# A token chain moved into another attention, and a third exponent bank where an attention runs alone

**Profile.** How to read it: one execution, slowest core, us unless ns; L and a number is a source line. 1 busy time by engine, 2 the same in 40 slices (tenths; PEclk the granted TensorE clock), 3 DMA queues, 4 the chain that set the end, 5 groups by cost and what they waited for, 6 DMA issues and landing times.

```text
span 859.8 us, 17503 instructions
## 1 busy us (share of the span) xinstructions
PE 683.2 (79%) x6973; PEld 506.7 (59%) x6989; DVE 505.3 (59%) x1225; ACT 341.6 (40%) x773; POOL 136.2 (16%) x243
## 2 busy tenths in 40 slices
PE   6648986468899969877999878877998797875697
PEld 6326863245677647745776557645787476553376
DVE  0453425555635499765544588765544898653666
ACT  0223222445533335545543435445543442553431
POOL 5130014300102033000102132000112130001000
PEclk9956986569999889989999879989998999897799
DMA  9720003200000500000000000000000000000000
GB/s 186 145 37 1 2 1 61 39 2 2 2 2 2 100 2 1 11 5 2 2 2 1 2 0 1 11 5 2 2 2 2 1 1 13 2 2 1 1 1 13
DMA packets 23849, 14.36 MB, mean 17 GB/s; under 512 B 14426, under 2 KB 23642, under 8 KB 23770
## 3 DMA queue, kind: packets, MB, share of 16 engines
q1 hardware_dynamic: 16426, 10.86, 6.8%
q10 hardware_dynamic: 7344, 2.39, 1.5%
HBM read 12.16 MB, written 1.09 MB: 15 GB/s over the span
## 4 chain that ended last, share of the span: by engine, by line
PE 53%; DVE 21%; ACT 14%; issue 6%; ACTq 4%; POOL 2%; POOLq 0%; DVEq 0%
PE bank L685 7%; ACT pt L983 7%; PE bank L826 7%; PE bank L771 5%; DVE hid L1507 4%; PE bank L752 4%; PE bank L556 3%; PE bank L667 3%; PE bank L808 3%; PE bank L711 3%; PE bank L809 2%; PE bank L673 2%; PE bank L668 2%; DVE gsum L1497 2%; ACTq L885 2%
## 5 line engine op out<-in xcount | busy, mean ns | idle before, releaser
L1337 DVE TENSOR_REDUCE pmax<-bank 128x1 f32<-128x512 f32 (+14 forms) x252 | 134.3, 541 | 108.8 <-PE bank L714 63.2
L983 ACT ACTIVATE pt<-bank 128x512 f32<-128x512 f32 (+5 forms) x308 | 138.2, 482 | 111.9 <-PE bank L673 32.7
L808 PE MATMUL bank<-ht_m,wt_hi 128*128 128x384 bf16 (+3 forms) x264 | 90.7, 350 | 31.1 <-DVE hid L1507 30.7
L826 PE MATMUL bank<-w2s,hid 128*128 128x128 f32 (+4 forms) x792 | 105.7, 279 | 0.4 <-DVE hid L1507 0.4
L826 PEld LDWEIGHTS bank<-w2s,hid 128*128 128x128 f32 (+2 forms) x792 | 101.4, 190 | 5.8 <-DVE hid L1507 0.9
L1016 ACT ACTIVATE silu<-bank 128x384 f32<-128x384 f32 (+2 forms) x132 | 59.5, 463 | 100.3 <-PE bank L809 99.2
L685 PE MATMUL bank<-v,pt 128*128 128x65 f32 (+3 forms) x648 | 88.5, 281 | 5.7 <-ACT pt L983 5.7
L809 PE MATMUL bank<-ht_m,wt_lo 128*128 128x384 bf16 (+3 forms) x264 | 89.8, 347 | 0.0
L685 PEld LDWEIGHTS bank<-v,pt 128*128 128x128 f32 (+3 forms) x648 | 78.3, 187 | 15.3 <-issue 5.2
L1507 DVE TENSOR_TENSOR hid<-bank,silu 128x384 f32<-128x384 f32 (+2 forms) x132 | 65.9, 519 | 32.9 <-ACT silu L1016 32.1
L752 PE MATMUL bank<-fqm,fk 128*128 128x128 bf16 x576 | 60.5, 219 | 20.8 <-ACT pt L983 19.6
(11 more groups left out here) (242 smaller groups left out, 1279.2 us busy)
## 6 DMA issues: line engine op xcount, KB each, us to landing
xs<-in_x SPq DMA_DIRECT2D x8, 1024.0 KB, 11.5
hid<-in_w ACTq DMA_DIRECT2D x4, 320.0 KB
out_dram<-res SPq DMA_DIRECT2D x4, 192.0 KB, 2.3
pt<-bias_ext SPq DMA_DIRECT2D x1, 576.0 KB, 7.7
pt<-in_w ACTq DMA_DIRECT2D x1, 340.0 KB, 11.8
hid<-in_tok_w SPq DMA_DIRECT2D x1, 288.0 KB
out_dram<-res SPq DMA_DIRECT2D x4, 64.0 KB, 1.7
const<-in_const ACTq DMA_DIRECT2D x1, 212.5 KB, 3.0
```

What stands on the lines that cost most here:

```text
L808: nc.tensor.matmul(dst, wt(wt_hi, first + c, r), ht_m[:, a:z], start=True, stop=False)
L826: last = nc.tensor.matmul(dst[0:w, C * e0:C * (e0 + ne)], hid[0:r, t % 2, c, q0:q0 + w], w2s[0:r, C * blk:C * (blk + ne)], start=(c == 0), ...
L983: nc.scalar.activation(pt[0:kw, g % PT_RING, 0:m * w], bank[2 + g % 2][0:kw, 0:m * w], ACT.Exp, scale=scale_).then_inc(s_exp, 1)
L1337: nc.vector.tensor_reduce(parts[:, n:n + 1], bank[g % 2][0:w, 0:cols[1] - cols[0]], AX.X, ALU.max).then_inc(s_red, 1)
```

**Timings so far.**

- median of 3 runs: 859.53 us (859.25 to 860.37)
- profiled execution: 861.56 us, span 859.8 us, mean granted TensorE clock 0.886
- PE busy (matmul): 683.2 us, 79% of the span
- DVE busy: 505.3 us, 59%
- ACT busy: 341.6 us, 40%
- POOL busy: 136.2 us, 16%
- chain that ended last, by engine: PE 53%, DVE 21%, ACT 14%, issue 6%
- attention 1 of batch 0 alone, 71.4 to 123.0 us: PE busy 48.58, DVE 19.84, ACT 13.55 us; clock 0.90
- chain from it to attention 2 of batch 0, 123.0 to 164.8 us: PE busy 21.19, DVE 22.96, ACT 13.55 us; clock 0.58

**Task.**

```python
def reference(x, txt, ...):
    h = concat([rfft_patches(x) @ W.T, txt], axis=1)        # tokens, B x 1056 x 64
    h = h + attn1(_layernorm(h))                            # one head, full, with relative bias
    h = h + ffn(_layernorm(h))

def attn1(x):
    q, k, v = split(_layernorm(x) @ qkv_w + qkv_b)
    a = softmax(q @ k.T + rel_bias) * scale
    return _layernorm(a @ v @ proj_w + proj_b)

def ffn(x):
    q, k, v = rope(rmsnorm(x) @ wq.T, wk.T, wv.T)           # 4 heads of 16, 2 of keys and values
    x = x + softmax(causal(q @ k.T / 4)) @ v @ wo.T         # "attention 2"
    w = top2(softmax(rmsnorm(x) @ router.T))                # 8 experts, 170 hidden each
    return x + sum(w[e] * (silu(f @ w1[e].T) * (f @ w3[e].T)) @ w2[e].T)
```

**Modification.** The second half of a batch's token chain (TOK_TAIL: turn1, qkv1, split1, stack1) makes the queries and keys of attention 1 from the normalized tokens. For batch 1 it stood behind the whole chain that leads to batch 0's attention 2. It now stands inside the first 32 pieces of that attention; attention 1 of batch 1, which needs it, begins behind them. Exponent banks are chosen by exp_banks: three for attention 1 of batch 0 (bank 4 is the third) and for attention 2 of the last batch (bank 5), two elsewhere; the least recently used is taken, and waits follow from what last used it.

```diff
+TAIL_AT = [6, 12, 16, 20, 26, 32]
...
-ORDER += of_pass(-1, A1 + place(X_END + HEADS, (TOK_X + TOK_HEAD + TOK_TAIL, START_AT)))
+ORDER += of_pass(-1, A1 + place(X_END + HEADS, (TOK_X + TOK_HEAD, START_AT[:len(TOK_X + TOK_HEAD)])))
 for _b in range(B - 2):
-    ORDER += of_pass(_b, A12_TOK + place(MOE + MOE_END, (X_END + HEADS, X_AT), (TOK_HEAD + TOK_TAIL, NEXT_AT)))
+    ORDER += place(of_pass(_b, A12_TOK), (of_pass(-1, TOK_TAIL), TAIL_AT)) if _b == 0 else of_pass(_b, A12_TOK)
+    ORDER += of_pass(_b, place(MOE + MOE_END, (X_END + HEADS, X_AT), (TOK_HEAD + TOK_TAIL, NEXT_AT)))
...
-        up_in, down_in = [0] * 6, [0] * 6
+        up_in, down_in, exp_in = [0] * 6, [0] * 6, [0] * 6
+        self.exp_bank, self.exp_over = {}, {}
...
                 self.exp[s] = nk
-                self.after_up[s], up_in[2 + nk % 2] = up_in[2 + nk % 2], 0
+                k = min(exp_banks(kind, b), key=lambda k: exp_in[k])
+                self.exp_bank[nk], self.exp_over[s], exp_in[k] = k, exp_in[k], nk + 1
+                self.after_up[s], up_in[k] = up_in[k], 0
+                self.after_down[s], down_in[k] = down_in[k], 0
...
+def exp_banks(kind, b):
+
+
+    return (2, 3, 4) if kind == "E1" and b == 0 else (2, 3, 5) if kind == "E2" and b == B - 1 else (2, 3)
...
                 def exp_bank(*s):
 
-                    g = plan.exp[s]
-                    if g >= 2:
-                        pe.wait_ge(s_exp, g - 1)
+                    k = plan.exp_bank[plan.exp[s]]
+                    if plan.exp_over[s]:
+                        pe.wait_ge(s_exp, plan.exp_over[s])
                     if plan.after_up[s]:
                         pe.wait_ge(s_u, plan.after_up[s])
-                    return bank[2 + g % 2]
+                    if plan.after_down[s]:
+                        pe.wait_ge(s_res, plan.after_down[s])
+                    if k == 5:
+                        pe.wait_ge(s_ao1, NT * B)
+                    return bank[k]
...
-                    nc.scalar.activation(pt[0:kw, g % PT_RING, 0:m * w], bank[2 + g % 2][0:kw, 0:m * w], ACT.Exp,
+                    nc.scalar.activation(pt[0:kw, g % PT_RING, 0:m * w], bank[plan.exp_bank[g]][0:kw, 0:m * w], ACT.Exp,
```

**Forecast.** Latency was taken to bound the kernel in the stretch the moved steps leave. Gains of 8 (move), 3 (bank, last attention) and 0.5 us (bank, first) sum to 11.5, giving 848.0 us, range 843.0 to 854.0.

**After the run.** Run time went down by 0.93%.

The changed kernel took 851.70 us, the median of four executions (849.87 to 853.18), against 859.39 us for the kernel before (859.14 to 860.37). The ratio is 0.9907, with a 95% interval of 0.9887 to 0.9928, so the gain is 7.7 us. That lies inside the predicted range, and the time is 3.7 us above the predicted one.

A forecast was written before the change was run, and what follows sets the result against it.

The forecast's parts named there:

- Taking the chain out of the gap: Before batch 0's second attention: without batch 1's turn, projection, split and stack there, it starts about 13.7 us earlier.
- ACT has room for all of the 7.31 us: First 32 pieces of batch 0's second attention, 11.8 us: ScalarE, busy 2.34 us, can absorb its 7.31 us of moved work.
- 5.5 us of lengthening: Batch 0's second attention grows by 5.5 us from the moved steps, between 2 and 8 or so.
- 8 us net: Moving batch 1's steps into batch 0's second attention gains about 8 us after the lengthening there.
- the excess: First 32 pieces of batch 0's second attention: moved work exceeds slack, VectorE 5.14 against 3.3 us, TensorE 8.28 against 2.9.
- The third bank in the last attention: Last attention's long and short tiles: ScalarE runs exponents back to back, near 3.8 us off, of which 3 taken.
- the pace of two exponents: Last attention: two full exponents estimated at 0.98 us against 1.22 us now, so 0.24 us off each turn.
- The third bank in the first attention: First attention, where TensorE is already busy 48.6 of 51.6 us: a gain of 0.5 us.
- The strongest case against a gain: Moved steps hold TensorE's queue at half clock, stalls exceed 13.7 us by about 5, bank gives nothing: 864 us; slower 0.03.
- The sum: Whole kernel: 8 us from the move plus 3 and 0.5 from the third banks, 11.5 us gained.

**Why the prediction was right in its direction and 3.7 us too low in its time.**

**The main cause of the gain of 7.7 us: the last attention became 5.3 us shorter, as a third exponent bank lets ScalarE run without waiting its turn, and moving the token chain gave 3.2 us net, 13.5 taken away and 10.3 given back.** With the third bank in the last attention alone the kernel's ratio to the one before was 0.9936, and with the move alone 0.9956. In the traces attention 1 of batch 0 took 1.8 us more, and the three remaining stretches, in which nothing was meant to change, came out 1.9 us shorter together.

**The main cause of what is missing: ScalarE's part of the moved steps stands ahead of the exponents of attention 2's first full tile, where ScalarE is in the loop that sets the pace.** The move takes 13.5 us away ahead of batch 0's attention 2 and gives 10.3 back inside it: 3.5 before that attention's first full tile and 6.7 within it. With ScalarE's split and stack copies for batch 1 cut to one column, the tile took 7.71 us instead of 12.24, against 5.52 before the change: 4.5 of the 6.7 us go with ScalarE's copies, nearly all of the 4.8 by which the lengthening exceeded the 5.5 that were predicted. The other 2.2 us stay with TensorE's and VectorE's moved work. With the steps placed ahead of the tile it took 5.52 us, but the stretch ahead of it grew by 5.1 us, so by the traces that placement saved 1.8 us from the end of attention 1 on; the kernel took 848.25 instead of 851.70 us.

ScalarE's timeline of the kernel after, in that tile:

```profile
182.07 0.37 ACT L1010 COPY fqm<-bank 128x256 bf16<-128x256 bf16 x1 [0.40 <-PE bank L738]
182.34 0.68 ACT L950 CAST ql<-qkv 128x576 bf16<-128x576 f32 x1
182.91 0.67 ACT L951 CAST ka<-qkv 128x576 bf16<-128x576 f32 x1
183.48 0.67 ACT L952 CAST ka<-qkv 128x576 bf16<-128x576 f32 x1
184.05 0.62 ACT L953 COPY v<-qkv 128x512 f32<-128x512 f32 x1
184.57 0.24 ACT L954 COPY v<-qkv 32x64 f32<-32x64 f32 x1
184.72 1.80 ACT L999 ACTIVATE pt<-bank 128x512 f32<-128x512 f32 x3
```

The first exponents' scores were ready before 183.5, but five split copies stand between the copy of the queries and the exponents, 2.4 us. TensorE's timeline shows what that does to the queue behind:

```profile
185.44 0.38 PE L768 MATMUL bank<-fqm,fk 128*128 128x128 bf16 x4 [2.03 <-ACT pt L999]
185.66 0.74 PE L610 MATMUL bank<-identb,ql 128*128 128x128 bf16 x9
187.82 0.69 PE L610 MATMUL bank<-identb,ka 128*128 128x128 bf16 x5 [1.42 <-ACT qt L960]
```

It waits 2.03 us for an exponent's bank and then 1.42 us for a bank that ScalarE's stack copies must empty. After the first of these waits the granted clock falls to the lower level, 1.2 GHz, and stays there from about 186 to 193 us:

```profile
182.00:186.00 4.00, 1.81 (x25) 1.24 (x22) 2.82 (x5) 3.79 (x9) 0.00 (x0) 1.00 0.00 0
186.00:190.00 4.00, 2.58 (x22) 1.98 (x20) 1.23 (x3) 3.66 (x7) 0.00 (x0) 0.52 0.00 0
190.00:194.00 4.00, 3.97 (x32) 2.60 (x30) 1.80 (x5) 3.22 (x7) 0.00 (x0) 0.62 0.01 2
```

The columns are the stretch, its length, the busy time of PE, PEld (TensorE's weight loads), DVE, ACT and POOL with their instructions, the clock, the DMA share and GB/s. With both the split and the stack copies cut the clock was at full speed throughout this tile, so a part of the 4.5 us came by way of TensorE's clock; how large a part was not separated.

**Taking the chain out of the gap: right.** The prediction put 13.7 us on it; the first score of attention 2 comes 13.5 us sooner after attention 1's end.

**"ACT has room for all of the 7.31 us", with 5.5 us of lengthening and 8 us net: wrong, and the largest error.** It measured ScalarE's room over the 11.8 us up to the first full tile. But positions 20, 26 and 32 of the list, where the split and the stacks stand, lie beyond that tile's first step (19) and among its exponents, where there is no such room. The lengthening was 10.3 us, and with the third banks taken out and only the move left the kernel took 856.22 us, a ratio of 0.9956 (0.9942 to 0.9969), so the move gains 3.8 us by the ratio, 4.3 by its trace, and not 8.

**The 3.5 us ahead of the tile.** The prediction had TensorE and VectorE pay for the excess. That fits: the stretch grew by 3.53 us, TensorE's busy time in it by 3.82 (8.98 to 12.80) and VectorE's by 2.13 (8.50 to 10.63), and 3.2 of the 3.5 us stayed when ScalarE's copies were cut. Which of the two engines sets it was not separated by a run.

**The third bank in the last attention: the mechanism right, the size off.** The prediction expected ScalarE to run back to back and took 3 us; the attention lost 5.3 us, and with this bank alone the kernel took 854.06 us, a ratio of 0.9936 (0.9911 to 0.9961). The mis-sized term is the pace of two exponents: 0.98 us was used, which is the length of a group of two with the whole of the last one's duration in it. Eight in a row take 3.60 us, so six more than two cost 2.62, which is 0.87 us for each further two. The period of 1.22 us shrinks by 0.35 a turn and not by 0.24, and the three middle long tiles gained 1.06, 1.36 and 1.40 us. The later two gained more because their exponents are shorter, 0.87 and 0.77 us for a pair, while the turn stayed at 1.22: the eight took 4.54 and 4.44 us before and 3.19 and 3.03 after, 1.35 and 1.41 less. The mean of 0.44 us that the prediction had at hand makes 0.88 us for two, which is close to the 0.87 measured; the 0.98 does not follow from it. The Trainium skill, ScalarE: Activation LUTs, section "What ACT_TABLE_LOAD costs", says that successive activations overlap by some 93 ns; this trace agrees, since a group of two (0.98 us) is longer than two starts of the same pair (0.87 us) by 0.11 us.

**The third bank in the first attention: 0.5 us predicted.** Three and two banks with an early clock rise differ by 1.0 us in that attention, and with a late one by 0.4; over the whole kernel the ratio with this bank alone was 0.9987 (0.9967 to 1.0007), which does not tell it from nothing.

**What nobody priced: when the clock rises.** In the profiled execution after the change, attention 1 took 1.8 us longer in spite of its third bank. The granted clock stayed at 0.50 until about 87 us, and until about 80 us in the kernel before. It is not the bank: with the third bank there alone the clock was at full speed from 79 us, and with two banks there (the bank in the last attention alone) it was late as well. A late rise costs 2.2 to 2.9 us by the traces. The changed kernel's four executions spread by 3.3 us (849.87 to 853.18 us); only the slowest was traced, so that the rise makes this spread is likely and not shown. The Trainium skill, TensorE: Matmul & The Clock Gate, section "Part 1: The HAM clock gate", calls the number of slow matmuls at a kernel's start variable from run to run. These traces show the like in the middle of a kernel: the rise came at 79 us in one run and at 87 us in another whose steps are the same up to there. The median of four executions may thus carry an error of this size either way, and the gain of 7.7 us is 6.2 to 9.7 by the ratio's interval.

The strongest case against a gain, TensorE held at half clock by the moved steps for more than the 13.7 us removed, did not come about, though its first half did: the clock fell for some 7 us in the first full tile.

**The sum came out near by luck in part.** The predicted gain of 11.5 us was 3.8 too large. The move was taken 4.8 us too high against the trace and the first attention 2.3 too high, while the last attention was taken 2.3 too low, and 1.9 us came from stretches for which nothing was forecast. These parts, from one trace on either side, add up to 8.6 us against the medians' 7.7.

**What to carry to other kernels.**

Room on an engine is read at the very place where a step is put. In an in-order queue, position in the list decides, so count the positions first and then take the busy time of the stretch they fall in; a stretch where the same engine is in the loop that sets the pace has no room, whatever its share of idle time says. Moving a serial chain under other work does not return its whole length, here 3.8 of 13.5 us, and the same steps a few positions earlier did better by 1.8 us in the traces (3.4 by the ratios).
When two buffers make two engines take turns, a third is worth the turn's idle time, and the pace to expect is the distance of two starts in an unbroken group, not a group's duration divided by its count. Where the pieces get shorter and the turn does not, the third buffer is worth more.

**What the runs showed of the hardware.**

- The rise of TensorE's granted clock in the first attention came at 78 to 80 us in five profiled executions and at about 87 us in three, worth 2.2 to 2.9 us in the attention's length. Among them are an early and a late one (the runs with ScalarE's copies cut) whose steps are the same up to there.
- Between batch 0's attention 2 and batch 1's, from the last copy of queries of one to the first of the other, the eight traces have 136.5 to 139.2 us, and 137.4, 139.0 and 139.2 in the three whose steps are the same there.
- ScalarE's copies cut from 576 columns to 9 (one column of nine tiles) still had 0.23 us each, against 0.67, and began 0.11 us apart instead of 0.57; from the accumulator banks, one column took 0.15 to 0.16 us.
- Some executions of the kernel before took 865 us on one chip where most took 860, at granted clocks of 0.884 to 0.890 against 0.888 to 0.892. No trace of such an execution was taken, so the cause is open. Two traced executions of other kernels also stood 5 us above the rest of theirs (859.07 against some 854, 852.25 against some 847), and in both the clock rose late in the first attention; that accounts for at most 2.9 of the 5 us.
